# Routing weights brought to 128 partitions by DMA reads from DRAM in place of a selection matmul

**Profile.** One profiled execution on the slowest core, in us unless ns is written; L12 is line 12 of the kernel. 1 busy time (PEld: TensorE's weight loads), 2 busy tenths in 40 slices (PEclk: granted clock), 3 DMA queues, 4 the chain that ended last, 5 costly groups with the idle time before them and its releaser, 6 DMA issues.

```text
span 203.1 us, 3376 instructions
## 1 busy us (share of the span) xinstructions
PE 151.7 (75%) x1264; PEld 114.0 (56%) x1264; DVE 143.3 (71%) x360; ACT 94.7 (47%) x129; POOL 42.9 (21%) x41
## 2 busy tenths in 40 slices
PE   0453004555796976996487799999999999999992
PEld 0240004244695766995375377767666666777661
DVE  0486554449999999899949858777798555666561
ACT  2129004884699995894434522236423332222220
POOL 1000000119978557696200000000000000000000
PEclk9999555555588555698555999999999999999997
DMA  6967857500389200120000120000000100000001
GB/s 152 299 248 184 179 141 156 139 10 0 113 178 243 87 3 0 55 53 0 5 0 0 55 52 0 3 0 2 0 3 0 52 0 3 2 0 0 5 0 52
DMA packets 7641, 12.55 MB, mean 62 GB/s; under 512 B 3976, under 2 KB 5768, under 8 KB 6952
## 3 DMA queue, kind: packets, MB, share of 16 engines
q1 hardware_dynamic: 7176, 11.49, 21.6%
q10 hardware_dynamic: 448, 0.84, 1.6%
HBM read 9.71 MB, written 2.62 MB: 61 GB/s over the span
## 4 chain that ended last, share of the span: by engine, by line
PE 54%; DVE 24%; DMA 14%; issue 5%; ACT 1%; SPq 0%; ACTq 0%
PE ps L982 15%; PE ps L957 7%; PE ps L959 7%; PE ps L958 7%; DMA QS<-qd 6%; DMA qd<-QT 5%; DVE wl L618 4%; PE ps L880 4%; DVE mx L582 4%; PE ps L970 3%; DMA x_sb<-x 3%; PE ps L896 2%; PE ps L866 2%; DVE Sm L583 2%; PE ps L862 1%
## 5 line engine op out<-in xcount | busy, mean ns | idle before, releaser
L494 ACT ACTIVATE egu<-ps,winv 128x512 f32<-128x512 f32 x34 | 23.4, 688 | 50.8 <-PE ps L959 50.7
L799 DVE SCALAR_TENSOR_TENSOR egu<-ps,winv,egu 128x512 f32<-128x512 f32 x34 | 25.4, 748 | 19.2 <-ACT egu L494 19.2
L982 PEld LDWEIGHTS ps<-eds,egu 128*128 128x128 f32 x272 | 35.4, 192 | 6.2 <-DVE egu L807 1.6
L982 PE MATMUL ps<-eds,egu 128*128 128x128 f32 x272 | 36.3, 276 | 0.5 <-DVE egu L807 0.5
L957 PE MATMUL ps<-xh,wh 128*128 128x512 f16 x68 | 26.1, 384 | 0.0
L958 PE MATMUL ps<-xl,wh 128*128 128x512 f16 x68 | 26.0, 383 | 0.0
L959 PE MATMUL ps<-xh,wl 128*128 128x512 f16 x68 | 26.0, 383 | 0.0
L359 POOL TENSOR_TENSOR Pl<-KS,Ph 128x616 f16<-128x616 f32 x16 | 22.0, 1377 | 14.2 <-ACT KS L403 13.5
L807 DVE TENSOR_TENSOR egu<-egu,ps 128x512 f32<-128x512 f32 x32 | 21.9, 684 | 1.1 <-PE ps L970 0.3
L402 ACT ACTIVATE Ph<-Sm,bias 128x616 f16<-128x616 f32 x16 | 13.1, 818 | 10.0 <-DVE Sm L583 10.0
L880 PE MATMUL ps<-ch,Ph 128*77 128x128 f16 x128 | 14.1, 276 | 4.4 <-POOL Pl L359 1.9
(11 more groups left out here) (116 smaller groups left out, 238.9 us busy)
## 6 DMA issues: line engine op xcount, KB each, us to landing
QS<-qd SPq DMA_DIRECT2D x2, 1152.0 KB
KS<-kd SPq DMA_DIRECT2D x6, 231.0 KB
egu<-eg SPq DMA_DIRECT2D x1, 1088.0 KB, 7.6
egu<-eu SPq DMA_DIRECT2D x1, 1088.0 KB, 9.6
eds<-ed SPq DMA_DIRECT2D x1, 1088.0 KB, 11.8
qd<-QT SPq DMA_DIRECT2D x2, 384.0 KB, 6.4
x_sb<-x SPq DMA_DIRECT2D x4, 128.0 KB, 5.4
od<-QT SPq DMA_DIRECT2D x2, 256.0 KB, 2.0
```

The costliest lines, as they stand in the source:

```text
L494: nc.scalar.activation(sg[:, n % 2], ps[:, n % 2, :], ACT.Silu, scale=winv[:, 0:1]).then_inc(silu_ready, 1)
L799: i = nc.vector.scalar_tensor_tensor(out=up_dst[:, m % 2], in0=ps[:, 2 + m % 2, :], scalar=winv[:, 1:2], in1=sg[:, m % 2], op0=ALU.mult, o ...
L982: last = mm(ps[:, 6, P * r:P * (r + 1)], hw[:, n % 2, P * r:P * (r + 1)], eds[:, u], start=(at == 0 and r == 0), stop=(at == UNITS - 1 and ...
```

**Old kernel.**

| what | value |
|---|---|
| time, median of 3 runs | 202.85 us (202.84 to 203.63) |
| the profiled execution: its own time, and its span | 204.91 us, 203.1 us |
| TensorE matmul busy; VectorE busy; ScalarE busy | 151.7; 143.3; 94.7 us |
| busy of 10 us, 140 to 150 us: TensorE, VectorE | 10.00, 8.19 us |
| busy of 10 us, 180 to 190 us: TensorE, VectorE | 10.00, 6.12 us |
| routing matmul (L970), seen 27 times after 118 us | 381 ns each |
| weights copy of the second half (L430): start, length | 156.78, 0.58 us |
| store of the attention result (od), from issue to landing | 2.0 us |
| store of 128 KB of the output (out), from issue to landing | 2.3 us |
| DMA share and rate, 160 to 165 us (two such stores) | 0.19, 52 GB/s |

**Computes.**

```python
topk_w = topk_w / (topk_w.sum(-1, keepdims=True) + 1e-20) * 2.5
g = jnp.einsum('th,eih->eti', x, expert_gate)     # 32 experts, i = 64
u = jnp.einsum('th,eih->eti', x, expert_up)
outs = jnp.einsum('eti,ehi->eth', jax.nn.silu(g) * u, expert_down)
final = (gathered * topk_w[:, :, None]).sum(1)
shared = _mlp(residuals, shared_gate, shared_up, shared_down)   # i = 128
x = x + final + shared
```

**Modification.** The weights stay f32. Their transpose (`WT`, 32 x 512) is stored in DRAM (`wd`), and SyncE reads each row back into 64 partitions, in groups of two units (two DMAs of 256 KB), into four slots (`WB`) laid over `QS`. A slot is read anew once `h_ready` tells that its units are done. The VectorE steps that split the weights in three, the constant `sel`, its load, and `routing` are gone.

```diff
+WBN = 2
+GRPS = 4
...
+    wd = nc.dram_tensor("wd", (HALVES, PAIRS, 2, TOK), F32).ap()
...
+            def store_routing(hf):
+                sp.wait_ge(wT_ready, hf + 1)
+                sp.dma_start(wd[hf].rearrange("u a n -> (u a) n"), WT[:, hf]).then_inc(w_dram, 16)
+                sp.wait_ge(w_dram, 16 * (hf + 1))
+
+            def spread_routing(hf, g):
+                slot = g % GRPS
+                if hf or g >= GRPS:
+                    f, j = (hf, g - GRPS) if g >= GRPS else (0, g - GRPS + PAIRS // WBN)
+                    sp.wait_ge(h_ready, f * UNITS + WBN * (j + 1) + 1)
+                for a in range(2):
+                    sp.dma_start(WB[P // 2 * a:P // 2 * (a + 1), slot],
+                                 wd[hf, WBN * g:WBN * (g + 1), a].partition_broadcast(P // 2)).then_inc(wb_loaded[slot], 16)
...
+            store_routing(0)
+            for g in range(PAIRS // WBN):
+                spread_routing(0, g)
+            store_routing(1)
+            for g in range(GRPS):
+                spread_routing(1, g)
+            store_rows(0)
+            for g in range(GRPS, PAIRS // WBN):
+                spread_routing(1, g)
+            store_rows(1)
...
-                if at == step.get("w3", NT):
-                    act.wait_ge(w3T_psum, hf + 1)
-                    nc.scalar.copy(W3T[:, hf], ps[0:3 * NE, MISC, 0:TOK // 2].bitcast(BF16)).then_inc(w3T_ready, 1)
+                if at == step.get("w", NT):
+                    act.wait_ge(wT_psum, hf + 1)
+                    nc.scalar.copy(WT[:, hf], ps[0:NE, MISC, :]).then_inc(wT_ready, 1)
...
-                nc.vector.tensor_tensor(w3[:, :, 0], wgt[:, :, :], factor, ALU.mult)
-                yield from after(nc.vector.tensor_tensor(wgt[:, :, :], wgt[:, :, :], factor, ALU.mult))
-                yield from after(nc.vector.tensor_tensor(wres[:, :, :], wgt[:, :, :], w3[:, :, 0], ALU.subtract))
-                yield from after(nc.vector.tensor_copy(w3[:, :, 1], wres[:, :, :]))
-                nc.vector.tensor_tensor(w3[:, :, 2], wres[:, :, :], w3[:, :, 1], ALU.subtract).then_inc(w3_ready, 1)
+                nc.vector.tensor_tensor(wgt[:, :, :], wgt[:, :, :], factor, ALU.mult).then_inc(w_ready, 1)
+                yield
...
-                        v.wait_ge(wb_psum, hf * PAIRS + u)
-                        i = nc.vector.tensor_tensor(hw[:, m % 2], h1[:, m % 2], ps[:, 4 + m % 2, :], ALU.mult)
+                        g, j = divmod(u - 1, WBN)
+                        g += hf * (PAIRS // WBN)
+                        if j == 0:
+                            v.wait_ge(wb_loaded[g % GRPS], 32 * (g // GRPS + 1))
+                        i = nc.vector.tensor_tensor(hw[:, m % 2], h1[:, m % 2], WB[:, g % GRPS, j], ALU.mult)
...
-            def routing(n):
-
-                hf, u = n // UNITS, n % UNITS - 1
-                if u == 0:
-                    pe.wait_ge(w3T_ready, hf + 1)
-                if n == 1:
-                    pe.wait_ge(pT_high, NT)
-                    pe.wait_ge(pT_low, NT)
-                if u >= 0:
-                    mm(ps[:, 4 + n % 2, :], sel[:, u], W3T[:, hf], start=True, stop=True).then_inc(wb_psum, 1)
```

More of the change, by code:

```diff
@@ L43, with block_kernel @@
 VC = 3 * HD + 1
-def block_kernel(nc, x, ctxT, wattn, gwT, gbias, eg, eu, ed, cf32, cbf16, cf16, csel, out):
+def block_kernel(nc, x, ctxT, wattn, gwT, gbias, eg, eu, ed, cf32, cbf16, cf16, out):
     kd = nc.dram_tensor("kd", (HALVES, PARTS, HD, C, KV), BF16).ap()
@@ L71, in block_kernel @@
         ch = sb("ch", [P, P], F16)
-        sel = sb("sel", [3 * NE, PAIRS, P], BF16)
         identf = cf[:, 0:P]
@@ L115, in block_kernel @@
         qres = x1[:, 1].rearrange("p l d -> p (l d)")
-        QS = sb("QS", [ROWS, HALVES, C * RR, BH], BF16)
+        QS = sb("QS", [P, HALVES, C * RR, BH], BF16)
+        WB = QS[:, :].rearrange("p f c n -> p (f c n)").bitcast(F32)[:, 0:GRPS * WBN * TOK]\
+            .rearrange("p (g w n) -> p g w n", g=GRPS, w=WBN)
         KS = sb("KS", [P, HALVES, C, KV], BF16)
@@ L147, in block_kernel @@
         wsum = sb("wsum", [P, RL])
-        w3 = sb("w3", [P, RL, 3, NE], BF16)
-        W3T = Sm.rearrange("p b g i j -> p (b g i j)")[0:3 * NE, 0:TOK].bitcast(BF16)\
-            .rearrange("p (f n) -> p f n", f=HALVES)
+        WT = sb("WT", [NE, HALVES, TOK])
         flat = egu[:, :, :, :].rearrange("p k u m -> p (k u m)")
@@ L220, in block_kernel @@
         gscore_ready = sem("gscore_ready")
-        w3_ready = sem("w3_ready")
-        w3T_psum = sem("w3T_psum")
-        w3T_ready = sem("w3T_ready")
+        w_ready = sem("w_ready")
+        wT_psum = sem("wT_psum")
+        wT_ready = sem("wT_ready")
+        w_dram = sem("w_dram")
+        wb_loaded = [sem(f"wb_loaded{i}") for i in range(GRPS)]
         g_psum = sem("g_psum")
         u_psum = sem("u_psum")
-        wb_psum = sem("wb_psum")
         silu_ready = sem("silu_ready")
@@ L253, in block_kernel @@
         POST = {0: dict(proj=11, turn=12.75, logits=13),
-                1: dict(proj=2, turn=7, logits=9, w3=15)}
+                1: dict(proj=2, turn=7, logits=9, w=15)}
         PER_OP, PER_OP_END, PER_OP1 = 5, 2, 3
@@ L291, in spread_queries @@
                 sp.wait_ge(q_dram, 16 * (hf + 1))
-                sp.dma_start(QS[:, hf].rearrange("p c n -> p (c n)"),
+                sp.dma_start(QS[0:ROWS, hf].rearrange("p c n -> p (c n)"),
                              qd[hf].rearrange("a e c n -> (a e) (c n)").unsqueeze(1)
@@ L305, in _ @@
             sp.dma_start(gb[:, :], gbias.partition_broadcast(P)).then_inc(s_gw, 16)
-            sp.dma_start(sel[:, :, :], csel).then_inc(s_gw, 16)
             sp.wait_ge(v_ordered, 1)
@@ L314, in _, with store_rows @@
                 sp.dma_start(CT[:, hf], od[hf].rearrange("c r e n -> e c r n")).then_inc(c_spread[hf], 16)
-            for hf in range(HALVES):
+            def store_routing(hf):
[10 more added lines that the diff above has]
+                                 wd[hf, WBN * g:WBN * (g + 1), a].partition_broadcast(P // 2)).then_inc(wb_loaded[slot], 16)
+            def store_rows(hf):
                 sp.wait_ge(y_ready, hf + 1)
                 sp.dma_start(token_view(out, hf)[0], rows_of(y, hf, 0)).then_inc(s_out, 16)
+            store_routing(0)
[8 more added lines that the diff above has]
+            store_rows(1)
             sp.wait_ge(s_out, 32 * HALVES)
@@ L420, in post @@
                     if hf:
-                        act.wait_ge(w3_ready, hf)
+                        act.wait_ge(w_ready, hf)
                     logits = ps[:, MISC, 0:RL * NE].rearrange("p (r e) -> p r e", e=NE)
@@ L678, in gate_weights @@
                 yield from after(nc.vector.tensor_tensor(repl[:, :, :], repl[:, :, :], msk[:, :, :], ALU.not_equal))
+                if hf:
+                    v.wait_ge(wT_psum, hf)
                 yield from after(nc.vector.tensor_tensor(wgt[:, :, :], gs[:, :, :], repl[:, :, :], ALU.mult))
@@ L682, in gate_weights @@
                 yield from after(nc.vector.reciprocal(wsum[:, :], wsum[:, :]))
-                if hf:
-                    v.wait_ge(w3T_psum, hf)
                 factor = wsum[:, :].unsqueeze(2).broadcast_to([P, RL, NE])
-                nc.vector.tensor_tensor(w3[:, :, 0], wgt[:, :, :], factor, ALU.mult)
-                yield from after(nc.vector.tensor_tensor(wgt[:, :, :], wgt[:, :, :], factor, ALU.mult))
-                yield from after(nc.vector.tensor_tensor(wres[:, :, :], wgt[:, :, :], w3[:, :, 0], ALU.subtract))
-                yield from after(nc.vector.tensor_copy(w3[:, :, 1], wres[:, :, :]))
-                nc.vector.tensor_tensor(w3[:, :, 2], wres[:, :, :], w3[:, :, 1], ALU.subtract).then_inc(w3_ready, 1)
+                nc.vector.tensor_tensor(wgt[:, :, :], wgt[:, :, :], factor, ALU.mult).then_inc(w_ready, 1)
+                yield
             now = [0]
@@ L865, in scores @@
                         h = n % NH
-                        last = mm(ps[:, bank, SKV * i:SKV * (i + 1)], QS[:, hf, :, n],
+                        last = mm(ps[:, bank, SKV * i:SKV * (i + 1)], QS[0:ROWS, hf, :, n],
                                   KR[:, hf * (B // HALVES) + n // NH, SKV * h:SKV * (h + 1)], start=False, stop=(i == CH - 1))
@@ L914, in post @@
                 if at == step["logits"]:
-                    pe.wait_ge(s_gw, 48)
+                    pe.wait_ge(s_gw, 32)
                     pe.wait_ge(xlow_ready, hf + 1)
@@ L920, in post @@
                     last.then_inc(logits_psum, 1)
-                if at == step.get("w3", NT):
-                    pe.wait_ge(w3_ready, hf + 1)
+                if at == step.get("w", NT):
+                    pe.wait_ge(w_ready, hf + 1)
                     for r in range(RL):
-                        last = nc.tensor.transpose(ps[0:3 * NE, MISC, 64 * r:64 * (r + 1)].bitcast(BF16),
-                                                   w3[:, r].rearrange("p a e -> p (a e)"), identb)
-                    last.then_inc(w3T_psum, 1)
```

(7 more changed lines are left out.)

**Predicted.** The prediction took TensorE to bound the expert stage and summed 202.85 - 6.9 (matmuls) + 5.5 (first delay) + 2 (second half) + 2.5 (clock) + 0.5 (VectorE) = 206.5 us, between 202.0 and 210.5.

**After the run.** The kernel now needs 3.9% more time.

The changed kernel takes 211.72 us (211.27 to 212.26, 4 runs) against 203.24 us of the kernel before on the same chip: ratio 1.0394, 95% interval 1.0308 to 1.048. On another chip it took 212.85 us against 204.45, ratio 1.0418 (1.0365 to 1.0472). It is slower by about 8.4 us. The profiled execution took 212.26 us and has a span of 210.4 us.

The account below looks back on a forecast made before the run.

Parts of the forecast that it names:

- Slower: Whole kernel: the change makes it slower, 206.5 us against 202.85; chance 0.79.
- 5.5 us of delay: First half: the down matmuls of the first expert unit begin 5.5 us late, waiting for weights through DRAM.
- The removal: Expert stage, bound by TensorE: taking out 32 routing matmuls of 0.215 us is worth 6.9 us.
- 0.5 for VectorE: First half: VectorE, at 82% there, takes 0.5 us back from the gain.
- The first wait: First half: store lands 2.0 us after issue, first reads take 4.3 us; TensorE stands still from about 117.5 to 124.5.
- The clock: After the first half's stall: TensorE runs 4 to 5 us at half rate, costing 2.5 us.
- The second half: Start of the second half: weights come near 163.7, where the multiply started at 161.12; costs 2 us more.
- The bandwidth: Reads in the expert stage: 512 KB per two units in some 4.4 us, 119 GB/s, expected to keep up.

**Why the prediction was right on the direction and wrong on the size.**

**The main cause.** The weights' way through DRAM is exposed once in each half, at the first group. With the reads' data taken from an input, so that nothing waits for the gate or the store, the kernel took 199.38 us against 204.77 before, with all 8 MB still read. With only the first half freed it took 201.81 us, and the changed kernel on the same chip 212.85 us. So the first half's wait, with the clock that falls in it, costs 11.0 us, the second half's 2.4, and without both the change is worth -5.4 us: 11.0 + 2.4 - 5.4 = 8.0 us, against 8.4 measured between 212.85 and 204.45. The 2.4 and the -5.4 come from two chips on which the kernel before differs by 0.3 us, most of what is missing; by the ratios the second half's wait comes to 3.1 us and the gain to 5.7.

**Slower: right.** 206.5 us was predicted, between 202.0 and 210.5, and 211.72 came, outside the range. The mechanism, a first read that waits for a store that waits for the gate, was the one that the runs show; two terms of the sum failed in size: the gain from the removed matmuls, and the first half's wait. To set the prediction's sum beside the runs it has to be sorted as they are. It counted 5.5 us of delay from where the down matmuls began before, with TensorE standing still for 7.0 us; the 1.5 us between the two are what the removal saves ahead of that point: the old kernel's own waits (0.55 us for the third bf16 part, 0.67 us for the copy of the weights), and part of two routing matmuls. So sorted:

| term | predicted | measured |
|---|---|---|
| matmul and split removed, no waits | -6.9 + 0.5 - 1.5 = -7.9 us | -5.4 us |
| first half's wait, with the clock | 7.0 + 2.5 = 9.5 us | 11.0 us |
| second half's wait | 2.0 us | 2.4 us |
| sum | +3.6 us | +8.0 us |

The sums differ by 4.4 us and the times by 5.2 (211.72 and 206.5); 0.4 of the rest is that the kernel before took 203.24 us and not 202.85.

**The removal was overrated by 2.5 us: the step that failed most.** The prediction let each of 32 routing matmuls give back 0.215 us, 6.9 in all, less 0.5 for VectorE. TensorE's side in the second half is as predicted: a unit takes 2.18 us, not 2.41. In the first half the gate of the second half runs beside the units. From that half's projection to the last down matmuls, 14 units with 13 routing matmuls, pass 35.62 us before:

```profile
122.26 1.06 PE L905 MATMUL ps<-wat,CT 128*128 128x128 f32 x8
...
157.88 1.05 PE L982 MATMUL ps<-eds,egu 128*128 128x128 f32 x8
```

In the changed kernel it is 34.55 us (131.46 to 166.01), a gain of 1.1 us where 13 x 0.215 = 2.8 were to be had. It is not the traffic: with the reads freed of their waits the same stretch took 34.67 us (119.49 to 154.16), a gain of 0.95. What took the other 1.8 us is in part shown by the traces:

- 0.4 us is a chain through ScalarE. From the gate's logits to the down matmuls two units on pass 4.85 us before and 4.86 in the changed kernel, though two routing matmuls are gone from them. Between the gate's sigmoid and the next silu ScalarE loads a table for 1.28 us; VectorE's product with that silu waits for it, and TensorE for VectorE. Before:

```profile
140.72 0.98 PE L918 MATMUL ps<-gw,xnT 128*128 128x32 f32 x8
...
145.57 1.16 PE L982 MATMUL ps<-eds,egu 128*128 128x128 f32 x8
```

In the changed kernel (the freed one has the same steps, with the same 0.88 and 0.40 us of waiting):

```profile
148.85 0.98 PE L947 MATMUL ps<-gw,xnT 128*128 128x32 f32 x8
...
150.16 1.28 ACT L523 ACT_TABLE_LOAD   x1
...
152.18 0.75 DVE L825 SCALAR_TENSOR_TENSOR egu<-ps,winv,egu 128x512 f32<-128x512 f32 x1 [0.88 <-ACT egu L523]
...
153.71 1.16 PE L999 MATMUL ps<-eds,egu 128*128 128x128 f32 x8 [0.40 <-DVE egu L836]
```

- 0.5 us is lost in the unit that waits 0.30 us for the multiply while VectorE works without a gap on the gate's steps, and 0.2 us where TensorE waits 0.28 us for the normalised rows.
- 0.2 us is the transpose of the weights, now f32: four matmuls take 0.44 us of TensorE where the bf16 ones took 0.22.
- The other 0.5 us comes in pieces of some 0.1 us; that they are VectorE's is not shown.

So the 2.5 us are, in that freed kernel: 0.3 us from the attention's last store to the first expert unit (1.25 gained where 1.5 was counted on), 0.2 us in which the projection waits for the reload of CT, 1.4 us in the 14 units (0.95 us where 2.8 less the predicted 0.5 was counted on), and 0.4 us in the second half. Another 0.4 us is in the sum itself: two of the 32 routing matmuls lie ahead of the point from which the 5.5 us of delay were counted, and were taken off twice. That makes 2.7, against the 2.5 by the times, whose own interval is 0.8 us either way.

**The first wait was put at 7.0 us and was 9.6.** The prediction let the store of the weights land 2.0 us after its issue, as the store of the attention result does. That one had an empty queue; this one stands behind a reload of 256 KB and took 3.99 us. Alone, in the second half, it took 1.60. The reads were given 4.3 us from the store's landing, and took 0.65 us of issue and 4.52 us more. That is 2.9 us more, of which 0.3 came back since the store left a little earlier beside TensorE's last work. On the chip where that half alone was freed, the changed kernel's wait was 9.21 us. Together with the clock's 2.5 us it makes 11.7, and freeing that half gave 11.0; 0.3 of the difference is the reload of CT, for which the projection waits only in the freed kernel, and the other 0.4 is within the scatter of the times. The Trainium skill, "DMA: Bandwidth & Descriptors", section "Anatomy of one DMA", puts the fixed part of a DMA on GpSimd's path at about 2 us, most of it the wait until the last byte is confirmed in memory. The lone store here, on SyncE's path, took 1.60 us, somewhat less.

**The clock: right, 2.5 us predicted and 2.5 measured between two traces.** With forty matmuls put into the wait the clock stayed at the 2.4 GHz level, and the way from the first expert unit to the next half's projection took 3.34 us, where it takes 5.86 in the changed kernel. There TensorE had been idle since 116.1 us; the granted clock was 0.84 on average from 118 to 122 and 0.50 from 122 to 130, 4 us of it full work. The Trainium skill, "TensorE: Matmul & The Clock Gate", Part 1, says that the throttled state is the default and that activity releases it; the trace agrees.

**The second half: right.** 2 us predicted, a wait of 2.02 us in the trace, and 2.4 us between two runs on different chips (3.1 by their ratios).

**The bandwidth: right.** 119 GB/s of demand were met. VectorE waited for reads at two groups of 16. With the waits gone, cutting 8 MB of reads to 2 changed nothing (199.38 us both).

**Where the repair would not have come from.** Issuing the store of the weights ahead of the reload of CT cut its landing from 3.99 to 1.63 us, and the time by 0.7 to 0.9 per cent only: the first reads, now directly behind the reload, took 5.68 us in place of 4.52, and the clock fell all the same.

**What to carry to other kernels.**

Data that goes through DRAM between two engines costs a store's landing, an issue and a read's landing in a row, 1.6 + 0.6 + 4.4 us in the changed kernel's better case; put it only where the consumer's first use lies that far behind the producer's last step, and ask it of the first use of every stage, since prefetched slots help only the later ones. Read a DMA's landing from a row with the same neighbours in its queue: behind a 256 KB reload a 64 KB store took 4.0 us, alone 1.6. And a wait of TensorE of this length must be priced with the clock that falls in it, here 2.5 us on top of 9.6. What taking work off the busiest engine is worth has to be checked against every chain beside it: one through ScalarE's table load kept its 4.86 us when two matmuls left it.

**What was not expected of the hardware.**

- The reads of one DRAM row into 64 partitions moved 223 to 235 GB/s with a DMA share of 1.00 to 1.07 (122 to 130 us), with no measurable effect on VectorE's multiply: it took 690 ns with them and 689 ns with nearly none, and 684 ns from PSUM in the kernel before. Taking its second operand from SBUF and not from PSUM made it no faster.
- The issue of one such DMA held SyncE for 0.61 us in the median (0.57 to 0.65), so the two of the first group alone take 1.2 us.
